# Every other chunk of attention weights, and the results, transposed by DMA instead of TensorE

**Profile.** One profiled execution on the slowest core, in us unless ns is written; L12 is line 12 of the kernel. 1 busy time (PEld: TensorE's weight loads), 2 busy tenths in 40 slices (PEclk: granted clock), 3 DMA queues, 4 the chain that ended last, 5 costly groups with the idle time before them and its releaser, 6 DMA issues.

```text
span 3037.7 us, 52348 instructions; the slowest of 8 cores (3030.8 to 3037.7 us)
## 1 busy us (share of the span) xinstructions
PE 2935.6 (97%) x17194; PEld 1501.0 (49%) x17536; DVE 1342.7 (44%) x2382; ACT 1151.2 (38%) x1979; POOL 134.0 (4%) x258
## 2 busy tenths in 40 slices
PE   5799999999999999999999999999999999999998
PEld 2344444444444445555555555555555544444444
DVE  5330232222222037777777777777777501410111
ACT  3222011211211136666666666666666612400000
POOL 1100000000000000000000000000000000000000
PEclk9999999999999999999999999999999999999999
DMA  9976231221222164445444444454444377765663
GB/s 230 221 153 125 66 106 52 79 92 53 78 92 60 54 171 86 81 87 112 75 100 95 92 95 93 96 99 92 89 84 85 64 160 160 203 140 115 128 128 82
DMA packets 196947, 324.44 MB, mean 107 GB/s; under 512 B 79952, under 2 KB 129232, under 8 KB 189008
## 3 DMA queue, kind: packets, MB, share of 16 engines
q0 software_dynamic: 36144, 136.33, 28.4%
q1 hardware_dynamic: 123536, 146.82, 15.5%
q10 hardware_dynamic: 37008, 37.90, 3.9%
HBM read 385.49 MB, written 71.30 MB: 150 GB/s over the span
## 4 chain that ended last, share of the span: by engine, by line
PE 92%; DMA 3%; DVE 2%; issue 2%; ACT 1%; DVEq 0%; SPq 0%; ACTq 0%
PE pb L670 27%; PE pb L722 14%; PE pb L577 14%; PE pb L569 14%; PE pb L631 5%; PE pb L611 4%; PE pb L598 4%; PE pb L688 3%; PE pb L553 3%; DMA xh_scr<-vst 1%; PE pb L513 1%; DMA xc<-xf 1%; PE pb L712 1%; DVE mnc L821 1%; PE pb L649 1%
## 5 line engine op out<-in xcount | busy, mean ns | idle before, releaser
L670 PE MATMUL pb<-xh,wring 128*128 128x512 bf16 x3938 | 966.2, 379 | 10.2 <-ACT xh L939 1.8
L670 PEld LDWEIGHTS pb<-xh,wring 128*128 128x128 bf16 x4096 | 378.2, 97 | 359.9 <-issue 3.9
L955 ACT ACTIVATE PT<-pb 128x512 bf16<-128x512 bf16 x576 | 344.0, 597 | 406.0 <-PE pb L611 293.9
L722 PE MATMUL pb<-z,wdring 128*128 128x512 bf16 x2007 | 449.3, 379 | 2.2
L577 PE MATMUL pb<-wv_b,xnT 128*128 128x512 bf16 x2005 | 443.7, 379 | 2.3
L569 PE MATMUL pb<-xnT,wk_b 128*128 128x512 bf16 x2004 | 442.2, 379 | 2.3
L947 ACT ACTIVATE P<-row,mn 128x512 bf16<-128x512 f32 x576 | 414.4, 720 | 9.0 <-DVE mn L825 6.3
L821 DVE TENSOR_REDUCE mnc<-row 128x1 f32<-128x512 f32 x576 | 390.9, 679 | 0.0
L811 DVE SCALAR_TENSOR_TENSOR row<-ramp,pb 128x512 f32<-128x512 f16 x448 | 307.3, 686 | 177.4 <-PE pb L598 151.9
L801 DVE TENSOR_TENSOR vst<-pb,bvB 128x512 bf16<-128x512 f32 x128 | 88.3, 692 | 570.3 <-PE pb L577 556.2
L722 PEld LDWEIGHTS pb<-z,wdring 128*128 128x128 bf16 x2048 | 200.4, 98 | 241.6 <-issue 0.2
(11 more groups left out here) (74 smaller groups left out, 1674.3 us busy)
## 6 DMA issues: line engine op xcount, KB each, us to landing
xin<-x SPq DMA_DIRECT2D x32, 1024.0 KB, 7.1
wring<-wg POOLq DMA_DIRECT2D x64, 512.0 KB, 5.1
wring<-wup POOLq DMA_DIRECT2D x64, 512.0 KB, 5.8
wdring<-wd POOLq DMA_DIRECT2D x64, 512.0 KB, 6.2
k_scr<-kst ACTq DMA_DIRECT2D x128, 128.0 KB, 1.9
v_scr<-vst SPq DMA_DIRECT2D x128, 128.0 KB, 1.8
kh<-k_scr SPq DMA_DIRECT2D x16, 1024.0 KB, 9.3
vh<-v_scr SPq DMA_DIRECT2D x16, 1024.0 KB, 10.4
```

Of the source, the lines that this page charges most:

```text
L670: ins = pe.matmul(pb[bank][:, 0:UCH], wring[n % 3][:, ft * 128:ft * 128 + 128], xh[:, ft * TOKF + u * UCH:ft * TOKF + u * UCH + UCH], star ...
L722: ins = pe.matmul(pb[bank + u][:, 0:UCH], w, zap(c, u), start=(c == 0), stop=(c == NCH - 1))
L955: ac.activation(PT[k % NPT][:], pt[t % 2][:, 0:512], AF.Copy).then_inc(sem["pt"], 1)
```

**Timings so far.**

- time, median of 3 runs: 3393.97 us (3044.81 to 3609.44)
- the profiled execution's own time: 3039.38 us
- its span in the profile (slowest core): 3037.7 us
- TensorE (PE) busy: 2935.6 us, 97%
- VectorE (DVE) busy: 1342.7 us, 44%
- ScalarE (ACT) busy: 1151.2 us, 38%
- DMA, mean over the span: 107 GB/s

**Task.**

```python
xn = _layernorm(x)
q, k, v = proj(Wq, bq), proj(Wk, bk), proj(Wv, bv)
scores = einsum('bhqd,bhkd->bhqk', q, k) / sqrt(D)
scores = where(causal, -inf, scores) + alibi_bias
probs = softmax(scores)
s = einsum('bhqk,bhkd->bhqd', probs, v) @ Wo.T + bo

h = fwht(xn * SU_ug) / 64
h = silu(h @ W_gate.T * ...) * (h @ W_up.T * ...)
g = silu(fwht(h * SU_dp) / 64 @ W_down.T * ...)
out = x + s * g
```

**Change tried.**

- Chunks with an even number are transposed by a DMA that SyncE issues, from the exponentials in SBUF straight to the transposed tile in SBUF. Chunks with an odd number are transposed on TensorE as before, through one PSUM bank instead of two.
- The results of the slots are transposed by such a DMA too.
- The products with V of successive slots alternate between two PSUM banks.
- V lies in DRAM by heads, with two columns of ones behind each head's 128, so that the load of a head is one contiguous row per partition and the store of a tile is cut into pieces of 130 elements.
- There are 8 instead of 6 buffers for the exponentials and 10 instead of 6 for the transposed ones; the products with V come 16 steps after the scores instead of 13.
- ScalarE issues the loads of K, Q and V and the stores of `y` in this stage, which SyncE issued before.

```diff
-    v_dram = nc.dram_tensor("v_scr", [S, E], BF16, kind="Internal").ap()
+    v_dram = nc.dram_tensor("v_scr", [H, 128, KT, 130], BF16, kind="Internal").ap()
...
-    NR, NPB, NPT = 12, 6, 6
+    NR, NPB, NPT = 12, 8, 10
...
-    LE, LT, LV, LO = 9, 11, 13, 15
+    LE, LT, LV, LO = 9, 11, 16, 17
...
+    def by_dma(k):
+        return k % 2 == 0
...
# SyncE
-                sp.dma_start(v_dram[t0:t0 + 128, vch * 512:vch * 512 + 512],
-                             vst[v % 4][:]).then_inc(sem["vs%d" % (v % 4)], 16)
+                sp.dma_start(v_dram[4 * vch:4 * vch + 4, :, t0 // 128, :].rearrange("h p d -> p h d"),
+                             vst[v % 4].rearrange("p (h d) -> p h d", d=130)).then_inc(sem["vs%d" % (v % 4)], 16)
...
+        def exps_transposed(k):
+            sp.wait_ge(sem["ex"], k + 1)
+            if k >= NPT:
+                sp.wait_ge(sem["pv"], k - NPT + 1)
+            sp.dma_start_transpose(PT[k % NPT].rearrange("p (b q) -> p b q", b=4), Pb[k % NPB][:],
+                                   ).then_inc(sem["pt%d" % (k % NPT)], 16)
+
+        def result_transposed(s):
+            h, j = s // NSLOT, s % NSLOT
+            sp.wait_ge(sem["oev"], s + 1)
+            o = h * TOKF + j * 128
+            sp.dma_start_transpose(OT_sb[:, o:o + 128].rearrange("p (b q) -> p b q", b=1), Ob[s % 2][:],
+                                   ).then_inc(sem["ot%d" % (s % 2)], 16)
+
+        for i in range(NST):
+            k = i - LE - 1
+            if 0 <= k < NK and by_dma(k):
+                exps_transposed(k)
+            if 0 <= i - LO < NK and closes[i - LO]:
+                result_transposed(slot_of[i - LO])
...
# TensorE
-        def result_transposed(s):
...
         def times_v(k):
...
-            pe.wait_ge(sem["pt"], group_of_chunk[k] + 1)
+            if by_dma(k):
+                pe.wait_ge(sem["pt%d" % (k % NPT)], 16 * (k // NPT + 1))
+            else:
+                pe.wait_ge(sem["pt"], k // 2 + 1)
...
-            if c == 0 and slot_of[k] >= 1:
-                pe.wait_ge(sem["oev"], slot_of[k])
+            s = slot_of[k]
+            if c == 0 and s >= 2:
+                pe.wait_ge(sem["oev"], s - 1)
...
-                ins = pe.matmul(pb[5][:, 0:129], PT[k % NPT][:, b * 128:(b + 1) * 128],
+                ins = pe.matmul(pb[5 + s % 2][:, 0:129], PT[k % NPT][:, b * 128:(b + 1) * 128],
...
-            if 0 <= i - LT < NK:
+            if 0 <= i - LT < NK and not by_dma(i - LT):
                 exps_transposed(i - LT)
-            if 0 <= i - LO < NK and closes[i - LO]:
-                result_transposed(slot_of[i - LO])
...
# ScalarE
             if k >= NPB:
-                ac.wait_ge(sem["tp"], group_of_chunk[k - NPB] + 1)
+                if by_dma(k):
+                    ac.wait_ge(sem["pt%d" % ((k - NPB) % NPT)], 16 * ((k - NPB) // NPT + 1))
+                else:
+                    ac.wait_ge(sem["tp"], (k - NPB) // 2 + 1)
...
-            if 0 <= i - LT < NK:
+            if 0 <= i - LT < NK and not by_dma(i - LT):
                 exps_out(i - LT)
-            if 0 <= i - LO < NK and closes[i - LO]:
-                result_out(slot_of[i - LO])
...
+            if u == 1:
+                ac.wait_ge(sem["h2ev"], 2 * it + 2)
+                ac.dma_start(y_dram[:, it, :], yr[it % 3][:]).then_inc(sem["ys%d" % (it % 3)], 16)
+
+        def load_k(h):
+            ac.wait_ge(sem["qk"], CPH * (h - 1))
+            ac.dma_start(kh[h % 2][:], k_dram[h, :, :]).then_inc(sem["kh%d" % (h % 2)], 16)
+            ac.dma_start(qh[h % 2][:], q_dram[h, :, :]).then_inc(sem["qh%d" % (h % 2)], 16)
+
+        def load_v(h):
+            ac.wait_ge(sem["pv"], CPH * (h - 1))
+            ac.dma_start(vh[h % 2][:], v_dram[h].rearrange("p b d -> p (b d)")).then_inc(sem["vh%d" % (h % 2)], 16)
```

More of the change, by code:

```diff
@@ L164, in build_program @@
     kst = [cst(f"kst{i}", [128, 512], BF16) for i in range(4)]
-    vst = [cst(f"vst{i}", [128, 512], BF16) for i in range(4)]
+    vst = [cst(f"vst{i}", [128, 520], BF16) for i in range(4)]
     sstg = [cst(f"sstg{i}", [128, 512], BF16) for i in range(2)]
@@ L270, in build_program @@
     closes = [c == j for h, j, c in chunks]
-    group_of_chunk, group_of_slot, NTG = [0] * NK, [0] * (H * NSLOT), 0
-    for i in range(NST):
-        if 0 <= i - LT < NK:
-            group_of_chunk[i - LT] = NTG
-            NTG += 1
-        if 0 <= i - LO < NK and closes[i - LO]:
-            group_of_slot[slot_of[i - LO]] = NTG
-            NTG += 1
+    def by_dma(k):
+        return k % 2 == 0
     NQT = 16 * IT
@@ L369, in first_x_out @@
             sp.wait_ge(sem["h1ev"], k + 1)
-            sp.dma_start(xh_dram[:, ft, u * 512:u * 512 + 512], vst[k % 4][:]).then_inc(sem["vs%d" % (k % 4)], 16)
+            sp.dma_start(xh_dram[:, ft, u * 512:u * 512 + 512], vst[k % 4][:, 0:512]).then_inc(sem["vs%d" % (k % 4)], 16)
         def load_k(h):
@@ L424, in sync_program @@
-        sp.wait_ge(sem["h2ev"], 2 * IT)
-        sp.dma_start(y_dram[:, IT - 1, :], yr[(IT - 1) % 3][:]).then_inc(sem["ys%d" % ((IT - 1) % 3)], 16)
+        for h in range(2):
+            sp.dma_start(vh[h][:], v_dram[h].rearrange("p b d -> p (b d)")).then_inc(sem["vh%d" % h], 16)
+        def exps_transposed(k):
[4 more added lines that the diff above has]
+                                   ).then_inc(sem["pt%d" % (k % NPT)], 16)
@@ L427, in sync_program @@
         for r in range(3):
             sp.wait_ge(sem["ys%d" % r], 16 * len(range(r, IT, 3)))
-        sp.wait_ge(sem["al"], NK)
         for g in range(NCH // YQ):
@@ L465, in gpsimd_program @@
                 gp.dma_start(wk_b[:, h * E:(h + 1) * E], wk_d[h]).then_inc(sem["wk%d" % h], 16)
+            if m == NQU:
+                for r in range(4):
+                    gp.wait_ge(sem["vs%d" % r], 16 * (2 * FT // 4))
+                    ones = gp.memset(vst[r].rearrange("p (h d) -> p h d", d=130)[:, :, 128:130], 1.0)
+                ones.then_inc(sem["vone"], 1)
             if m == NQU + 1:
@@ L481, in gpsimd_program @@
         gp.dma_start(ramp[:], ramp_d[:]).then_inc(sem["table"], 16)
-        gp.memset(vh[0].rearrange("p (b d) -> p b d", d=130)[:, :, 128:130], 1.0)
-        gp.memset(vh[1].rearrange("p (b d) -> p b d", d=130)[:, :, 128:130], 1.0).then_inc(sem["vone"], 1)
         for n in range(3, NTILE):
@@ L599, in scores @@
                       start=True, stop=True).then_inc(sem["qk"], 1)
-        def group_free(t):
-            if t >= 2:
-                pe.wait_ge(sem["pt"], t - 1)
         def exps_transposed(k):
-            t = group_of_chunk[k]
+            t = k // 2
             pe.wait_ge(sem["ex"], k + 1)
-            group_free(t)
+            if t >= 1:
+                pe.wait_ge(sem["pt"], t)
             for b in range(4):
-                ins = pe.transpose(pt[t % 2][:, b * 128:(b + 1) * 128], Pb[k % NPB][:, b * 128:(b + 1) * 128],
+                ins = pe.transpose(pt[1][:, b * 128:(b + 1) * 128], Pb[k % NPB][:, b * 128:(b + 1) * 128],
                                    ident_b[:])
             ins.then_inc(sem["tp"], 1)
-        def result_transposed(s):
[L616 to L619, removed]
         def times_v(k):
@@ L678, in tensor_program @@
                     first_transform(it - 1, part)
-        pe.wait_ge(sem["pt"], NTG)
+        pe.wait_ge(sem["ot0"], 16 * (H * NSLOT // 2))
+        pe.wait_ge(sem["ot1"], 16 * (H * NSLOT // 2))
         for w in range(2 * FT):
@@ L794, in vector_program @@
                         dv.wait_ge(sem["vs%d" % (k % 4)], 16 * (k // 4))
-                    dv.tensor_copy(vst[k % 4][:], pb[4 + k % 2][:, 0:512]).then_inc(sem["h1ev"], 1)
+                    dv.tensor_copy(vst[k % 4][:, 0:512], pb[4 + k % 2][:, 0:512]).then_inc(sem["h1ev"], 1)
             v = ev_dve(m)
@@ L800, in vector_program @@
                 dv.wait_ge(sem["vs%d" % (v % 4)], 16 * (v // 4 + 2 * FT // 4))
-                dv.tensor_add(vst[v % 4][:], pb[m % 4][:, 0:512],
-                              bvB[:, vch * 512:vch * 512 + 512]).then_inc(sem["evV"], 1)
+                if v == 0:
+                    dv.wait_ge(sem["vone"], 1)
+                dv.tensor_add(vst[v % 4].rearrange("p (h d) -> p h d", d=130)[:, :, 0:128],
+                              pb[m % 4].rearrange("p (h d) -> p h d", d=128),
+                              bvB[:, vch * 512:vch * 512 + 512].rearrange("p (h d) -> p h d", d=128),
+                              ).then_inc(sem["evV"], 1)
         def distances(i):
@@ L831, in result_scaled @@
             if s >= 2:
-                dv.wait_ge(sem["tp"], group_of_slot[s - 2] + 1)
-            own.after(dv.reciprocal(rinv[:, s % 2:s % 2 + 1], pb[5][:, 128:129]))
-            dv.tensor_scalar(Ob[s % 2][:], pb[5][:, 0:128], rinv[:, s % 2:s % 2 + 1], None,
+                dv.wait_ge(sem["ot%d" % (s % 2)], 16 * (s // 2))
+            own.after(dv.reciprocal(rinv[:, s % 2:s % 2 + 1], pb[5 + s % 2][:, 128:129]))
+            dv.tensor_scalar(Ob[s % 2][:], pb[5 + s % 2][:, 0:128], rinv[:, s % 2:s % 2 + 1], None,
```

(9 more changed lines are left out.)

**Effect.** Faster: a run takes 1.6% less time than it did.

| | before | after |
|---|---|---|
| time, median of all runs | 3501.7 us (3044.81 to 3620.87) | 2996.73 us (2989.51 to 3224.62) |
| the profiled execution's own time | 3039.38 us | 2993.81 us |
| span of the slowest core, of the quickest core | 3037.7, 3030.8 us | 2992.3, 2955.3 us |

The ratio of after to before is 0.9838, with a 95% interval of 0.9811 to 0.9866. Of 3044.8 us, 1.62% is 49 us, where 82 us were forecast: the time lies inside the range of 2930 to 3050 us, but the gain, 1.6%, is under the 2% to which the forecast gave a chance of 0.64. In a second measurement the same kernel gave 0.976 (0.9638 to 0.9882).

What follows compares the result with a forecast made beforehand. TensorE was taken to bound the attention stage, busy 195.27 to 196.97 of 200 us. Gains of 63 + 7 + 17 less 5 made 82 us, off 3044.8 us: about 2963 us, range 2930 to 3050 us.

Steps and rivals of the forecast that it cites:

- the stores of V become pieces of 260 B in a stage that TensorE bounds; I give them nothing: K/V stage: storing V in 260 B pieces was forecast to cost 0 us, since TensorE bounds that stage.
- A chunk's four transposes: Attention stage: they hold TensorE for 0.22 us per chunk; taking 288 of 576 chunks off it gives 63 us.
- the results' transposes: Attention stage: 128 transposes of results leave TensorE, each a quarter of a chunk's, giving 7 us.
- the wait for the scaled result: Attention stage: TensorE idles 17.3 us before products with V until VectorE scales the last result; second bank gains 17 us.
- the new waits: Attention stage: a few new waits on DMAs beside the weight loads, put at a loss of 5 us.
- The transposing DMA: Attention stage: at two or three times a plain 128 KB store's 1.8 us, it stays hidden behind 15 us of lead.
- The rival: Attention stage: transposing DMAs hold their queue 5.5 us each, 1,584 us for 288, time near 3350 us; slower by over 2%: 0.23.

**Why the forecast of 82 us was too large.**

**The main cause.** The attention stage gained what was forecast, and the stores of V, which the new layout cuts into pieces of 260 B, took a large part of it back in the stage of K and V ahead of it. The mean over the cores is 1331.7 - 1247.5 = 84.2 us gained in the attention stage, and 937.3 - 914.5 = 22.8 us lost in the stage of K and V, up to 34.4 us on the slowest core, which sets the time. With V's layout alone put back the K/V stage took 914.3 to 914.6 us on every core, and the kernel 0.970 of the time of before, 91 us of 3044.8, where the full change gave 0.984.

**The step that failed** is "the stores of V become pieces of 260 B in a stage that TensorE bounds; I give them nothing". It looked at who bounds the stage and not at what keeps that engine fed. Before, while a store landed in 1.8 us, TensorE's waits in that stage came to some 2 us on a core. Now, beside the x loads, a store lands in 10 to 13 us, the packets of the queue that carries the stores and the x loads take 50 to 66% of the DMA engines' time, core by core, instead of 21 to 23%, the x loads land in 13 to 14 us instead of 5 to 7, VectorE stops for both, and TensorE runs out of normalised x and of free PSUM banks. On the slowest core its waits in this stage sum to 27.9 us. The attention stage pays too: TensorE waits 3 to 9 us near its start for the gate's first block, 2.7 to 9.2 us with V's layout alone in the kernel before, and at most 1.5 us wherever V kept another layout.

**What makes a store dear** is not that it is cut in four times as many pieces: pieces of 256 B that begin on 256 B boundaries landed in 2.0 us and left the stage at 914.3 to 915.3 us. Nor is it their length: the same 256 B pieces placed 260 B apart landed in 9.6 us and the stage took 931.7 us on average. It is where the pieces lie; whether the boundary acts or the distance between neighbours, which changed with it, no run tells. The Trainium skill's page "DMA: Bandwidth & Descriptors" (section "How a descriptor splits into AXI transactions") says that the first transaction of a descriptor that doesn't start on a 256 B boundary starts at the boundary below it, and that the bytes fetched for nothing still cost. It says this of what is read; that stores pay, 9.6 against 2.0 us, is what these runs show. The table "Specifications" of the same page of the Trainium skill asks for at least 512 B for full rate, below which a transfer reads, modifies and writes. Here aligned stores of 256 B landed in 2.0 us, with 26.3% of the engines in their queue, and those of 1 KB in 1.8 us, with 21.7%: being under 512 B cost little, and the measurement decides.

**The steps that held.** A chunk's four transposes were put at 0.22 us of TensorE, 63 us for 288 chunks. Doing the remaining transposes twice, 288 x 4 transposes more with all else unchanged, lengthened the attention stage by 62.7 us on average: TensorE still bounds this stage, and this term was right in size. For the results' transposes (forecast at 7 us) and the wait for the scaled result (17 us), less the new waits, 84.2 - 62.7 = 21.5 us are left. That wait, 17.3 us before, doesn't show in the trace after. How the 21.5 us divide wasn't measured.

**The transposing DMA** was priced from a plain store of 128 KB, 1.8 us, and two or three times that was to stay hidden behind a lead of 15 us. On the slowest core it lands in 5.2 us in the median, 2.9 times the store, and holds its issuing queue for 1.2 us. It stays hidden, since in the median 14 us lie between its issue and the first product that uses it. One took 19.4 us, and TensorE waited once, for 7.0 us. The 5 us set aside for waits on DMAs were near: 0.4 us on the quickest core and 7.0 us on the slowest.

**The rival** that a transposing DMA would hold its queue for longer than the 4.4 us between two of them didn't come true: 1.2 us is what a whole 128x512 transpose holds it. The Trainium skill's page "VectorE: DVE Perf Modes" (section "The three transpose paths") gives the DMA over three times TensorE's time for one 128x128 block, 1309 against 390 ns. This trace agrees that the DMA is the slower path: a DMA of one block held its queue for 1.1 us and landed in 5.1 us in the median, while four blocks cost TensorE 0.22 us. Those 0.22 us are what counts here, since TensorE is the engine that sets the end.

**What stays open** is why the same stores cost 8 us of the stage in one profile of the kernel after and 23 us in the other, so the size of the net gain (0.984 and 0.976 of before in two measurements) isn't settled better than that. In the second measurement, at 2973.4 us, the forecast of 2963 us was missed by 10 us only; that nearness is the smaller price of the stores in that measurement, and not a step that the forecast had right.

**What to carry to other kernels.**

When a layout in DRAM changes, price the stores that fill it as well as the loads that it eases, and look at where the pieces lie: with room for two columns of ones behind 128 elements of 2 bytes, 63 of 64 pieces began off a 256 B boundary, counted from the tensor's start, and a store beside the x loads went from 2 to 10 us. An engine that is busy all the time in a stage bounds it only as long as the DMAs that feed it keep their landing times, so such a stage isn't free of cost for a change to its DMAs. And moving work from the engine that sets the end to a slower path pays when the path's latency fits into the pipeline, here 5 us for each transpose behind a lead of 14 us.

**What the runs showed of the hardware that was not expected.**

- The cost of a store follows the place of its pieces in DRAM, far more than their number or length: 31 stores of 512 pieces of 256 B went with 26.3% of the 16 engines in the queue that also carried the x loads, the same pieces 260 B apart with 53.1%, and the x loads beside them, unchanged in shape, went from 6.0 to 12.1 us.
- The same program on the same data lost 12 to 34 us of the K/V stage to this in one profile and 3 to 15 us in another, and differently on each core, while the stage without it repeats within 1 us on all cores.
- A transposing DMA of 128x512 in 2-byte elements, from SBUF to SBUF, lands in 2.4 us at best and in 5.2 us in the median beside the weight loads; one of 128x128 holds the queue for 1.1 us, nearly as long as one four times its size.
- Behind an idle time of 7.65 us TensorE took 5.45 us for 16 matmuls that take 3.62 us otherwise, and the longest of this group took 634 ns instead of 379; the granted clock, 1.00 from 1100 to 1117 us, was 0.51 from 1117 to 1124 us, the lower level of 1.2 GHz. Before, it was 1.00 from 1090 to 1150 us. So this wait cost some 1.8 us more than its own length.
